# Cross attention and RWKV layer: rows spread by TensorE, q_w first, up_w and down_w in four pieces, a value tile ahead of the scores

**Profiler page.** The page is one execution under the profiler, slowest core; times in us unless marked ns, Lnnn a source line. Parts: engine busy times, 40 slices in busy tenths (PEclk is TensorE's granted clock), DMA queues, the critical chain, the costliest instruction groups (busy, mean ns, idle before and its releaser), DMA issues.

```text
span 160.6 us, 2765 instructions; the slowest of 8 cores (151.0 to 160.6 us)
## 1 busy us (share of the span) xinstructions
PE 144.8 (90%) x1063; PEld 120.1 (75%) x1063; DVE 99.0 (62%) x244; ACT 74.4 (46%) x189; POOL 37.0 (23%) x57
## 2 busy tenths in 40 slices
PE   7999779999899850899999979999989999999992
PEld 7988656787687650788987769999928645888981
DVE  0483998889442503646676576364999996536813
ACT  3140716785830521857777589135400580208710
POOL 1000850000003700000000100680399678200000
PEclk9999999999999995569999999999999999999999
DMA  5999999998998999999994300000000000000001
GB/s 160 211 295 327 105 185 373 326 331 309 291 264 268 363 351 297 310 309 343 329 324 204 124 0 2 4 0 0 2 0 4 2 0 0 0 4 0 0 0 51
DMA packets 4273, 25.98 MB, mean 162 GB/s; under 512 B 588, under 2 KB 1016, under 8 KB 2596
## 3 DMA queue, kind: packets, MB, share of 16 engines
q1 hardware_dynamic: 4260, 25.81, 52.5%
HBM read 25.60 MB, written 0.20 MB: 161 GB/s over the span
## 4 chain that ended last, share of the span: by engine, by line
PE 49%; DMA 32%; DVE 4%; ACT 4%; POOL 4%; SPq 3%; issue 2%; DVEq 0%; ACTq 0%
DMA arena<-in_down_w 24%; PE PS L584 9%; DMA arena<-in_q_w 9%; PE PS L527 7%; PE PS L356 4%; PE PS L358 3%; PE PS L357 3%; POOL arena L1246 3%; PE PS L635 3%; PE PS L724 3%; PE PS L644 2%; PE PS L389 2%; PE PS L621 2%; PE PS L567 2%; PE PS L708 2%; ACT L752 2%
## 5 line engine op out<-in xcount | busy, mean ns | idle before, releaser
L527 PEld LDWEIGHTS PS<-arena 128*128 128x128 f32 x128 | 18.1, 209 | 1.8 <-issue 0.3
L527 PE MATMUL PS<-arena 128*128 128x100 f32 x128 | 17.8, 290 | 0.1
L1246 POOL TENSOR_TENSOR arena<-arena 128x400 f32<-128x400 f32 x15 | 15.3, 1038 | 10.1 <-ACT arena L899 7.3
L363 PE MATMUL PS<-arena 128*128 128x128 f32 x104 | 15.8, 309 | 1.0 <-POOL arena L1193 1.0
L363 PEld LDWEIGHTS PS<-arena 128*128 128x128 f32 x104 | 15.0, 222 | 2.0 <-POOL arena L1193 1.0
L584 PE MATMUL PS<-arena 128*128 128x100 f32 x128 | 15.9, 275 | 0.3 <-POOL arena L1233 0.3
L584 PEld LDWEIGHTS PS<-arena 128*128 128x128 f32 x128 | 15.5, 192 | 0.7 <-issue 0.6
L1122 DVE TENSOR_TENSOR_SCAN arena<-PS,arena 128x400 f32<-128x400 f32 x16 | 15.5, 972 | 0.0
L769 ACT ACTIVATE arena<-arena 100x461 f32<-100x461 f32 x16 | 10.7, 673 | 6.8 <-DVE arena L963 6.8
L356 PE MATMUL PS<-down_w_hi,hidden_lo 128*100 128x512 f32 x16 | 7.8, 488 | 6.4 <-DVE hidden_lo L1044 6.4
L833 ACT ACTIVATE arena<-arena 128x100 f32<-128x100 f32 x16 | 6.1, 378 | 11.7 <-DVE arena L1051 11.7
(11 more groups left out here) (183 smaller groups left out, 315.4 us busy)
## 6 DMA issues: line engine op xcount, KB each, us to landing
arena<-in_up_w SPq DMA_DIRECT2D x1, 4096.0 KB, 32.7
arena<-in_down_w SPq DMA_DIRECT2D x1, 4096.0 KB, 38.0
arena<-in_hk SPq DMA_DIRECT2D x4, 488.0 KB, 7.4
arena<-in_mix_w SPq DMA_DIRECT2D x1, 1280.0 KB, 16.1
arena<-in_v_w SPq DMA_DIRECT2D x1, 1024.0 KB, 13.1
arena<-in_q_w SPq DMA_DIRECT2D x2, 512.0 KB, 14.2
arena<-in_out_w SPq DMA_DIRECT2D x1, 1024.0 KB, 22.2
arena<-in_Wv SPq DMA_DIRECT2D x1, 1024.0 KB, 19.4
```

The source lines that it names most:

```text
L363: pe.matmul(PS[:, b, 0:P], w, w, start=True, stop=True)
L527: mm = pe.matmul(PS[:, UP_BANKS + j % 4, 0:T], up_w[:, k, j * P:(j + 1) * P], normed[:, k, :], start=(k == 0), stop=(k == KT - 1))
L1246: pool.tensor_tensor(Z[:, t, :, :], Z[:, t, :, :], r32, ALU.mult).then_inc(p_pool, 1)
```

**Timings so far.**

| what | us |
|---|---|
| time, median of 3 runs | 171.35 (170.58 to 172.14) |
| span of the profiled execution, slowest core (core 2) | 160.6 |
| that execution's own time | not recorded; the median run is 10.75 above the span |
| spans of the 8 cores | 159.2, 151.7, 160.6, 152.6, 151.0, 159.1, 152.4, 159.4 |
| mean granted clock of the 8 cores | 0.968, 1.000, 0.968, 1.000, 1.000, 0.979, 0.989, 0.979 |

**Computes.**

```python
# layer 0, per batch element: x = ctx (361, 512), latents (100, 512), 16 heads of 32
h = jnp.concatenate([x, latents], axis=1)
q = (latents @ q_w + q_b).reshape(b, k_len, NH, DH)
kv = (h @ kv_w + kv_b).reshape(b, p + k_len, NH, DH, 2)
kmat, v = (kv[..., 0], kv[..., 1])
attn = jnp.einsum('bkhd,bnhd->bhkn', q, kmat) / DH
attn = jnp.where(full_mask[:, None, None, :], attn, -jnp.inf)
attn = jax.nn.softmax(attn.astype(jnp.float32), axis=-1)
attn_out = jnp.einsum('bhkn,bnhd->bkhd', attn, v).reshape(b, k_len, H)
attn_out = attn_out @ out_w + out_b + residual
out = rmsnorm(attn_out, postnorm_w)
out = jax.nn.gelu(out @ mlp_w1 + mlp_b1) @ mlp_w2 + mlp_b2      # 512 -> 2048 -> 512
x = out + residual
...
# layer 1: RWKV time mixing (Wr, Wk, Wv, Wg, Wo) and channel mixing (fWr, fWk, fWv), all 512 x 512
```

**Change tried.** v_b and the mask are loaded as one row each, by ScalarE's queue, and spread over the partitions by a matmul with a row of ones, ahead of the keys; the warming products before them are 4, not 14. q_w is issued ahead of v_w. The remainders of v_w are made by GpSimd and VectorE, two tiles each. up_w is laid out and loaded as four pieces of 512 columns, down_w as four pieces of four tiles, each with its own semaphore; h/k_w, q_w, the vectors and the constants are stored so that each transfer reads one contiguous block. On TensorE the first value tile comes ahead of the first scores, each later one a step earlier, and ScalarE and VectorE follow that order.

```diff
-            sp.dma_start(flat(v_w_in), d["v_w"]).then_inc(v_in, 16)
             for half in range(2):
-                cols = slice(half * 2 * C, (half + 1) * 2 * C)
                 sp.dma_start(q_w[:, 2 * half:2 * half + 2, :, :].rearrange("p m k c -> p (m k c)"),
-                             d["q_w"][:, cols]).then_inc(q_in[half], 16)
-            sp.dma_start(mask_in[0:T, :].bitcast(I32), d["mask"].to_broadcast([T, NCTX])).then_inc(m_in, 16)
-            sp.dma_start(v_bias, d["v_b"].to_broadcast([P, C])).then_inc(vb_in, 16)
+                             d["q_w"][half * P:(half + 1) * P, :]).then_inc(q_in[half], 16)
+            sp.dma_start(flat(v_w_in), d["v_w"]).then_inc(v_in, 16)
...
-            sp.dma_start(flat(up_w), d["up_w"]).then_inc(up_in, 16)
+            for piece in range(UP_PIECES):
+                sp.dma_start(flat(up_w[:, piece, :, :]), d["up_w"][piece * P:(piece + 1) * P, :]).then_inc(up_in[piece], 16)
...
-            sp.dma_start(flat(down_w), d["down_w"]).then_inc(down_in, 16)
+            for piece in range(MT // DOWN_TILES):
+                sp.dma_start(flat(down_w[:, piece * DOWN_TILES:(piece + 1) * DOWN_TILES, :]),
+                             d["down_w"][piece * P:(piece + 1) * P, :]).then_inc(down_in[piece], 16)
...
# TensorE
-            keep_warm(14, 7, warm)
+            keep_warm(4, 7, warm)
+            pe.wait_ge(start_set, 2)
+            pe.wait_ge(vb_in, 16)
+            pe.matmul(PS[:, ROW_BANKS[0], :], ones_row, v_bias_row, start=True, stop=True).then_inc(row_spread, 1)
+            pe.wait_ge(mask_row_done, 1)
+            pe.matmul(PS[0:T, ROW_BANKS[1], 0:NKEY], ones_row[:, 0:T], mask_row, start=True, stop=True).then_inc(row_spread, 1)
...
-                if kt == 0:
-                    pe.wait_ge(vw_lo, KT)
-                    pe.wait_ge(q_split, 2)
-                if kt >= 2:
+                if kt < 2:
+                    pe.wait_ge(q_split, kt + 1)
+                else:
                     pe.wait_ge(v_out, kt - 1)
                 for k in range(KT):
+                    if kt == 0:
+                        pe.wait_ge(vw_lo_dve if k % 2 else vw_lo_pool, k // 2 + 1)
...
+            values(0)
             scores(0)
-            values(0)
+            values(1)
             scores(1)
-            values(1)
             turn(0, (0, 1))
+            values(2)
+            turn(0, (2, 3))
             scores(2)
-            turn(0, (2, 3))
-            values(2)
+            values(3)
             turn(1, (0, 1))
...
-            pe.wait_ge(up_in, 16)
             for j in range(MT):
+                if j % UP_TILES == 0:
+                    pe.wait_ge(up_in[j // UP_TILES], 16)
...
# ScalarE
+            act.dma_start(v_bias_row, d["v_b"]).then_inc(vb_in, 16)
+            act.dma_start(mask_in[0:1, :].bitcast(I32), d["mask"]).then_inc(m_in, 16)
             for k in range(KT):
                 act.wait_ge(hk_in[k], 16)
                 act.copy(h2[0][:, k, :], h_raw[:, k, :]).then_inc(h_hi, 1)
+                if k == 0:
+                    act.wait_ge(row_spread, 1)
+                    act.copy(v_bias, PS[:, ROW_BANKS[0], :]).then_inc(v_bias_done, 1)
...
                 if k == 1:
-                    act.wait_ge(down_in, 16)
                     act.wait_ge(down_hi, 1)
+                act.wait_ge(down_in[k // DOWN_TILES], 16)
...
# VectorE
+            dve.wait_ge(m_in, 16)
+            dve.wait_ge(start_set, 3)
+            dve.tensor_scalar(mask_row[:, 0:NCTX], mask_in[0:1, :].bitcast(I32), 0.0, -BIG,
+                              ALU.is_equal, ALU.mult).then_inc(mask_row_done, 1)
...
+                if k == 0:
+                    dve.wait_ge(row_spread, 2)
+                    dve.tensor_copy(mask_add[0:T, :], PS[0:T, ROW_BANKS[1], 0:NKEY]).then_inc(mask_done, 1)
...
                 if k == 0:
-                    dve.wait_ge(down_in, 16)
+                    dve.wait_ge(down_in[0], 16)
                     dve.tensor_copy(hi, down_w[:, k, :]).then_inc(down_hi, 1)
```

More of the change, by code:

```diff
@@ L27 @@
 RING = 3
+UP_PIECES = 4
+UP_COLS = HID // UP_PIECES
+UP_TILES = UP_COLS // P
+DOWN_TILES = 4
 SPLIT = 320
@@ L129, in xattn_rwkv_kernel @@
         mlp_at = top[0]
-        up_w = place(KT, HID)
+        up_w = place(UP_PIECES, KT, UP_COLS)
         down_w = place(MT, C)
@@ L161, in xattn_rwkv_kernel @@
         warm = S[:, 0, 0:P]
+        ones_row = S[0:1, 0, P:2 * P]
+        mask_row = S[0:1, 1, :]
+        v_bias_row = S.rearrange("p a b -> p (a b)")[0:1, 2 * NKEY:2 * NKEY + C]
         mask_in, v_bias, mask_add = place(NCTX), place(C), place(NKEY)
@@ L241, in bank @@
             return tiles(PS[:, b, 0:N])
+        ROW_BANKS = (4, 5)
         K_BANKS, Q_BANKS, SCORE_BANKS, V_BANKS = 0, 4, 0, (4, 5, 4, 5)
@@ L276, in xattn_rwkv_kernel @@
         q_in = [sem(f"q_w{half}_in") for half in range(2)]
-        c_in, rest_in, m_in, v_in, vb_in, up_in, ow_in, down_in = sems(
-            "vectors_in", "consts_in", "mask_in", "v_w_in", "v_bias_in", "up_w_in", "out_w_in", "down_w_in")
+        up_in = [sem(f"up_w{piece}_in") for piece in range(UP_PIECES)]
+        down_in = [sem(f"down_w{piece}_in") for piece in range(MT // DOWN_TILES)]
+        c_in, rest_in, m_in, v_in, vb_in, ow_in = sems(
+            "vectors_in", "consts_in", "mask_in", "v_w_in", "v_bias_in", "out_w_in")
+        mask_row_done, row_spread, v_bias_done = sems("mask_row_ready", "rows_spread", "v_bias_ready")
         L1W = [("mix_w1", mix_w1), ("mix_w2", mix_w2), ("dec_w1", dec_w1), ("dec_w2", dec_w2)] + list(l1_w.items())
         l1_in = {n: sem(f"{n}_in") for n, _ in L1W}
-        start_set, kw_hi, kw_lo, h_hi, h_lo, vw_hi, vw_lo = sems(
+        start_set, kw_hi, kw_lo, h_hi, h_lo, vw_hi, vw_lo_pool, vw_lo_dve = sems(
             "start_set", "k_w_rounded", "k_w_split", "h_rounded", "h_split", "v_w_rounded",
-            "v_w_split")
+            "v_w_split_by_pool", "v_w_split_by_vector")
         k_full, q_full_s, v_full, s_full, t_full, pv_full = sems(
@@ L324, in _ @@
             for k in range(KT):
-                sp.dma_start(hk[:, k, :], d["hk"][:, k * HK:(k + 1) * HK]).then_inc(hk_in[k], 16)
-            sp.dma_start(consts[:, 0:EARLY], d["consts"][:, 0:EARLY]).then_inc(c_in, 16)
-            sp.dma_start(flat(v_w_in), d["v_w"]).then_inc(v_in, 16)
-            for half in range(2):
-                cols = slice(half * 2 * C, (half + 1) * 2 * C)
-                sp.dma_start(q_w[:, 2 * half:2 * half + 2, :, :].rearrange("p m k c -> p (m k c)"),
-                             d["q_w"][:, cols]).then_inc(q_in[half], 16)
-            sp.dma_start(mask_in[0:T, :].bitcast(I32), d["mask"].to_broadcast([T, NCTX])).then_inc(m_in, 16)
-            sp.dma_start(v_bias, d["v_b"].to_broadcast([P, C])).then_inc(vb_in, 16)
-            sp.dma_start(consts[:, EARLY:NCONST], d["consts"][:, EARLY:NCONST]).then_inc(rest_in, 16)
-            sp.dma_start(flat(up_w), d["up_w"]).then_inc(up_in, 16)
+                sp.dma_start(hk[:, k, :], d["hk"][k * P:(k + 1) * P, :]).then_inc(hk_in[k], 16)
+            sp.dma_start(consts[:, 0:EARLY], d["vec"]).then_inc(c_in, 16)
+            for half in range(2):
+                sp.dma_start(q_w[:, 2 * half:2 * half + 2, :, :].rearrange("p m k c -> p (m k c)"),
+                             d["q_w"][half * P:(half + 1) * P, :]).then_inc(q_in[half], 16)
+            sp.dma_start(flat(v_w_in), d["v_w"]).then_inc(v_in, 16)
+            sp.dma_start(consts[:, EARLY:NCONST], d["consts"]).then_inc(rest_in, 16)
+            for piece in range(UP_PIECES):
+                sp.dma_start(flat(up_w[:, piece, :, :]), d["up_w"][piece * P:(piece + 1) * P, :]).then_inc(up_in[piece], 16)
             sp.wait_ge(q_full_s, KT)
@@ L385, in _ @@
             for m in range(KT):
+                if m == 0:
+                    pe.wait_ge(v_bias_done, 1)
+                    pe.wait_ge(mask_done, 1)
                 if m % 2 == 0:
@@ L474, in out_step @@
                         mm.then_inc(o_full, 1)
+            values(0)
             scores(0)
-            values(0)
+            values(1)
             scores(1)
-            values(1)
             turn(0, (0, 1))
+            values(2)
+            turn(0, (2, 3))
             scores(2)
-            turn(0, (2, 3))
-            values(2)
+            values(3)
             turn(1, (0, 1))
+            turn(1, (2, 3))
             scores(3)
-            turn(1, (2, 3))
-            values(3)
+            pv(0)
             turn(2, (0, 1))
-            pv(0)
+            pv(1)
             turn(2, (2, 3))
-            pv(1)
+            out_step(0)
             turn(3, (0, 1))
-            out_step(0)
             turn(3, (2, 3))
@@ L526, in _ @@
                         pe.wait_ge(rn_dve, k + 1)
-                    mm = pe.matmul(PS[:, UP_BANKS + j % 4, 0:T], up_w[:, k, j * P:(j + 1) * P], normed[:, k, :],
+                    mm = pe.matmul(PS[:, UP_BANKS + j % 4, 0:T], up_w[:, j // UP_TILES, k, (j % UP_TILES) * P:(j % UP_TILES + 1) * P], normed[:, k, :],
```

(86 more changed lines are left out.)

**Estimate beforehand.** The prediction took the slowest core's wait for down_w as the main bound: 160.6 - 8.7 (down_w) - 1.0 (head) = 150.9 us of span, plus 10.75 gives 161.6 us. It predicted 161.2 us, range 158.0 to 164.5 us.

**After the run.** The edit saved 5.4% of the run time.

| | before | after |
|---|---|---|
| time, median of 4 runs | 171.28 us (170.58 to 172.14) | 161.76 us (160.43 to 162.55) |
| ratio, 95% interval | | 0.9456 (0.9368 to 0.9543) |
| profiled execution: span of its slowest core | 160.6 us | 159.4 us, in an execution of 161.16 us |
| spans of the 8 cores in it | 151.0 to 160.6 us | 156.7 to 159.4 us |

The time fell by 9.5 us, the span of the profiled execution by 1.2 us. The two numbers do not fit together unless the execution profiled before was unlike the timed ones. The profiled one had none.

A forecast was written before the change was run, and what follows sets the result against it.

The forecast's parts named there:

- four pieces take 6.18 + 2.54 us away: First layer's MLP, slowest core: split down_w removes 6.18 us idle before the first down step and 2.54 us after its start.
- the pieces of up_w give nothing: First layer's MLP: up_w was there in time, so loading it in pieces gains nothing.
- The head gives 1.0 us: Kernel head: reordering removes most of 0.89 us waiting for q_w and 1.16 us before first scores; net 1.0 us.
- the 8.7 us that were counted for down_w alone: First layer's MLP: gain claimed from down_w in four pieces, the 6.18 us and 2.54 us waits together, 8.7 us.
- the 1.16 us before the first scores: Kernel head: TensorE's wait for the query's remainder, 1.16 us, to be mostly removed by a value tile ahead of the scores.
- The span becomes 150.9 us: Whole kernel, slowest core: span of 160.6 us less 8.7 us for down_w and 1.0 us for the head.
- The time is 10.75 us above the span: Whole kernel: the 10.75 us between time and span before was added to the new span, giving 161.6 us.
- The rival: Keys held back, 4 warming products, half-clock key products, down_w gain kept in part: about 173 us; slower by over 1%, 0.03.

**Why the forecast number held, and which of its steps did not.**

The main cause of the measured 9.5 us is a line that the prediction named only as a risk: the warming products ahead of the keys are 4 instead of 14. With 14, on two of the three chips of the later runs, two to eight cores drop to a granted clock of 0.81 during the key products, at 12 to 16 us, and stay there to the end (the low clock): a span of 168.0 us where an undisturbed core of the same execution had 150.6. That the timed runs of the first comparison had such cores is inferred from their time, as their clocks are not on record. The kernel before with that one number changed to 4 went from 171.26 to 161.04 us, ratio 0.9398 (0.9296 to 0.9500), which by itself is as large as the whole change's 0.9456; on the same chip the changed kernel with 14 again took 176.58 us, ratio 1.0327. On a chip where the low clock did not last, the kernel before took 161.16 us and the same edit in it made no difference (0.995). There the level of 0.81 came with 4 products as with 14 and left after 5 to 16 us, so the runs show that with 4 the lasting low clock is rare, not that its onset is prevented. Why fewer products help is shown only in part: with 4, the first key products run at little over half pace (1.88 us for four instead of 1.09) and TensorE does less before 10 us. What the chip weighs was not measured. All else in the change adds to nothing where the low clock does not last (161.73 us against 161.16) and costs 5.3 us where it does (176.58 against 171.26). The two halves of that balance are in the steps below.

- **The slowest core waits for down_w, and four pieces take 6.18 + 2.54 us away.** The mechanism was right and the gain was smaller. With the pieces alone, executions without the low clock went from 161.24 to 157.03 us (one of each), since a 2.7 us wait for the latents and biases followed in the same place. In the changed kernel no core waits over 0.3 us for its first down step, but that is so with down_w whole as well (163.14 us, landed by 55.2 us, first down step at 63.4 us or later). Four cores of the kernel before moved 253 to 271 GB/s from 8 to 28 us, all eight of the changed kernel 322 to 329, and there down_w comes early even in one piece. The prediction put the whole gain on the semaphores of the pieces and missed this second cause; whether the broadcasts or the blocks that were not contiguous held the four cores back was not tested. That the pieces of up_w give nothing was not tested alone.
- **The head gives 1.0 us: q_w ahead of v_w, a value tile ahead of the scores.** This step failed, in sign and in size. The wait for q_w went, but the keys start at little over half pace, and the new order puts VectorE's rounding of v_w (2.41 us) between the key remainders and the query remainders. TensorE then idles 2.50 us ahead of the first value tile; on the slowest core its clock goes to 0.50 from 24 to 30 us, and on seven of eight cores for some us. It idles another 1.46 us for ScalarE late in the attention, against 0.5 us before. The first down step comes at 63.3 to 66.0 us; on the fastest core of the kernel before it came at 57.72 us. With the old order of loads and value work put back, the changed kernel took 155.25 us where the kernel before took 161.16 and the changed kernel with 14 warming products 161.73, all on one chip. As the warming count made no difference there, the new order costs about 6.5 us. On another chip the kernel with the old order put back took 154.21 us and the kernel before with 4 warming products 161.04. So the rest of the change is worth 5.9 to 6.8 us where the low clock does not last, less than the 8.7 us that were counted for down_w alone. The prediction took the 1.16 us before the first scores for a gap that value work would fill, and did not ask what the first value tile waits for: the same remainder, plus v_w, now behind q_w.
- **The span becomes 150.9 us.** It became 159.4 us, 8.5 us more, by the steps above.
- **The time is 10.75 us above the span.** This failed too. The time is 1.76 us above the span after (161.16 and 159.4) and 1.78 us in the second profile of the kernel before (169.78 and 168.0). The 10.75 us mixed a profile without the low clock with timed runs that, by their time, had it. They were carried along as if fixed, and made up for the 8.5 us.
- **The rival.** It said that with 4 warming products the keys would run at half clock and end at 173 us. They did run slowly, for 8 products or so and not for 11 us, and that slow start is what came with the gain.

So 161.6 us was 150.9 + 10.75, and the measured 161.16 us of the profiled execution is 159.4 + 1.76: two errors of 8.5 and 9.0 us against each other. That the number held is luck.

The Trainium skill, "TensorE: Matmul & The Clock Gate", Part 1, tells of a peak-current limiter that takes a die to 13/16 of the clock once three of its cores run dense matmuls. The level agrees with the 0.81 of the traces. Its reach does not: in one execution cores 6 and 7 were at 0.829 and 0.828 while core 4 of their die kept 1.000, and the measurement decides. Nor was it the fate of every dense all-core kernel: with 4 warming products a lasting low clock came in 1 of 13 executions on two chips.

**What to carry to other kernels.**

Before a forecast is put on top of a profile, compare the profiled execution's span with the timed runs: the 10.75 us between them were, by all the runs here, no overhead but a different clock, and the whole gain lay in them. Warming TensorE ahead of dense all-core work is not free insurance; try fewer products and look at the granted clock of every core in every execution, not at one profile. When work is moved forward into a gap, list all that it waits for and the order of the engine that makes it: a 1.16 us gap became a 2.50 us one and a clock drop behind it.

**What the runs showed of the hardware.**

- The granted clock has a third level in these traces, 0.81, that comes for two, four, six or eight cores together and may last from 14 us to the end of a 168 us run. With 14 warming products cores had a mean near it in 25 of 27 executions on the first and third chip, with 4 in 1 of 13. On the second chip all eight cores of each of the three profiles had it, with 4 products as with 14, but only for 5 to 16 us from 15 to 20 us on.
- A product can run at half pace while the granted clock reads 1.00: the first four key products took 1.91 us at a granted 1.00 (4 to 12 us of core 6 after), the fourth group of four 1.01 us.
- Cores with the same transfers in the queue do not move them at one rate: from 16 to 20 and 20 to 24 us core 2 of the kernel before moved 104 and 186 GB/s, core 4 of the same execution 284 and 448 GB/s, at busy shares of 0.89 to 1.12. Without two broadcasts (397 KB together) and with contiguous blocks no core of the changed kernel was under 311 GB/s in these windows.
